# A two-layer graph network on one core: the second layer's first two groups gather from the finished part of the table, and TensorE adds the other rows

**Trace summary.** One profiled execution on the slowest core, in us unless ns is written; L12 is line 12 of the kernel. 1 busy time (PEld: TensorE's weight loads), 2 busy tenths in 40 slices (PEclk: granted clock), 3 DMA queues, 4 the chain that ended last, 5 costly groups with the idle time before them and its releaser, 6 DMA issues.

```text
span 2172.3 us, 33572 instructions
## 1 busy us (share of the span) xinstructions
PE 1614.6 (74%) x10597; PEld 1362.8 (63%) x10699; DVE 1318.4 (61%) x2134; ACT 536.3 (25%) x676; POOL 1594.5 (73%) x1675
## 2 busy tenths in 40 slices
PE   6999877887878878888866566676676776676675
PEld 5777666766767766776746555565665665665564
DVE  6988776676676666676633344455555455455567
ACT  4333322222222222222222122222222222222222
POOL 6777777777777777777567777777777777777775
PEclk8999999999999989989968877888787887877788
DMA  7333322222222222223222222222222222222221
GB/s 239 96 101 87 90 72 74 79 72 73 80 70 76 79 67 78 80 77 85 67 64 61 60 63 60 60 66 65 59 66 63 59 67 62 60 65 65 65 64 51
DMA packets 156041, 162.22 MB, mean 75 GB/s; under 512 B 62131, under 2 KB 127367, under 8 KB 155839
## 3 DMA queue, kind: packets, MB, share of 16 engines
q0 software_dynamic: 53184, 109.03, 19.0%
q1 hardware_dynamic: 70847, 36.90, 6.0%
q10 hardware_dynamic: 31936, 15.35, 2.5%
HBM read 142.35 MB, written 18.76 MB: 74 GB/s over the span
## 4 chain that ended last, share of the span: by engine, by line
POOL 54%; issue 27%; DMA 6%; DVE 5%; PE 5%; DVEq 1%; ACT 1%; POOLq 1%; ACTq 0%; SPq 0%
POOL gx L887 33%; POOL gx L805 17%; DMA gx<-x_table,ids_all 4%; POOL x1T L805 4%; PE ps L1366 2%; DVE mid L1994 1%; PE ps L1334 1%; DVEq L1954 1%; DVE mid L1999 1%; DVE mid L1996 0%; DMA x1n<-in_x_t 0%; DVE dot L1991 0%; DVE mid L1987 0%; POOLq L148 0%; DMA ids_all<-in_ids 0%
## 5 line engine op out<-in xcount | busy, mean ns | idle before, releaser
L887 POOL DMA_INDIRECT gx<-src_table,ids_all x831 | 793.5, 955 | 273.4 <-issue 265.9
L805 POOL DMA_INDIRECT gx<-x_table,ids_all x719 | 685.4, 953 | 228.7 <-issue 211.6
L1366 PE MATMUL ps<-onehot,mid 128*128 128x128 f32 x3324 | 394.6, 277 | 2.3 <-DVE acc L1958 1.8
L1366 PEld LDWEIGHTS ps<-onehot,mid 128*128 128x128 f32 x3324 | 386.7, 194 | 8.8 <-issue 5.7
L1334 PE MATMUL ps<-w,hid 128*128 128x128 f32 x1664 | 245.2, 310 | 172.6 <-DMA emb_in<-emb_d 104.3
L2285 DVE TENSOR_TENSOR mid<-ps,gx 128x1024 f32<-128x1024 f32 x103 | 126.1, 1224 | 365.3 <-DMA gx<-src_table,ids_all 364.6
L1594 PEld LDWEIGHTS ps<-bwin,onehot_t 128*128 128x128 f32 x1648 | 298.7, 280 | 56.9 <-issue 56.9
L1594 PE MATMUL ps<-bwin,onehot_t 128*128 128x128 f32 x1648 | 325.3, 378 | 0.0
L1581 PE MATMUL ps<-rel_in,ones_bf 1*128 1x512 bf16 x208 | 76.2, 452 | 331.9 <-DMA rel_in<-rel_d 289.5
L1334 PEld LDWEIGHTS ps<-w,hid 128*128 128x128 f32 x1664 | 236.7, 223 | 57.7 <-ACT hid L1011 55.0
L1932 DVE TENSOR_TENSOR onehot<-ps,rel 128x1024 f32<-128x1024 f32 x208 | 252.6, 1214 | 0.1
(11 more groups left out here) (245 smaller groups left out, 1644.1 us busy)
## 6 DMA issues: line engine op xcount, KB each, us to landing
gx<-src_table,ids_all POOLq DMA_INDIRECT x831, 2.6
gx<-x_table,ids_all POOLq DMA_INDIRECT x719
emb_in<-emb_d SPq DMA_DIRECT2D x208, 48.0 KB
bwin<-dst_table SPq DMA_DIRECT2D x104, 62.5 KB
emb_d<-onehot_t SPq DMA_DIRECT2D x39, 128.0 KB
emb_in<-emb_d SPq DMA_DIRECT2D x104, 32.0 KB
ids_all<-in_ids SPq DMA_DIRECT2D x200, 8.0 KB, 1.6
src_table<-onehot_t ACTq DMA_DIRECT2D x11, 256.0 KB
```

The lines of the kernel that those rows point to most:

```text
L805: pool.indirect_dma_start(out=rows[:, t, :], out_offset=None, in_=table, in_offset=bass.IndirectOffsetOnAxis(ap=ids_of(n, s)[:, t:t + 1], ...
L887: pool.indirect_dma_start(out=gx[s][:, t, :], out_offset=None, in_=src_table, in_offset=bass.IndirectOffsetOnAxis(ap=ids[s][:, t:t + 1], a ...
L1366: mm = pe.matmul(outs[c], mid[s][:, t, c * F:c * F + F], onehot[s][:, t, :], start=(t == 0), stop=(t == stop - 1))
```

**Starting point.**

- median of 3 runs: 2169.78 us (2164.22 to 2170.03)
- the profiled execution: 2174.05 us
- its span: 2172.3 us
- TensorE, share of the span: 74%
- TensorE weight loads: 63%
- VectorE: 61%
- ScalarE: 25%
- GpSimd: 73%
- mean granted TensorE clock: 0.869

**Reference program.**

```python
# layer 1: x <- layernorm(x + L0(x))
ss, vv = xs[senders], xv[senders]            # a gather of one row per edge
msg = segment_sum(w * (ss, vv, rhat), receivers)
x = layernorm(x + msg @ W_out / scale)

# layer 2: x <- layernorm(x + L1(x))
msg_in = concatenate([x[src], x[dst], edge_attr])
msgs = maximum(msg_in @ mW1 + mb1, 0) @ mW2 + mb2
agg = segment_sum(msgs, dst) / clip(cnt, 1)
upd = maximum(concatenate([x, agg]) @ uW1 + ub1, 0) @ uW2 + ub2 + x
return layernorm(x + layernorm(upd) * gamma + beta)
```

**Patch.** Layer 2's groups 0 and 1 (`OPEN_GROUPS`) no longer wait for the last five tiles. Their gathers read only the first 44 tiles of `src_table`: an index beyond them is out of bounds and writes nothing into its row, which was zeroed. For those rows TensorE multiplies one-hots of the edges' `src`, one for each of the five tiles, with the tables that lie in SBUF (`rest_tab`) and leaves the products in the PSUM banks to which the usual product of the group is then added. The edges' `src` of these two groups are turned once by TensorE in layer 1, stored as rows in DRAM, and read back to all partitions at the end of layer 1. Groups 0 to 7 of layer 2 rotate over four gather buffers instead of two; two of them lie in `rhat`. The ids of the first six groups are loaded during layer 1. The addition of `beta` to the last five tiles moves from GpSimd to VectorE. Some semaphores are shared to make room.

```diff
+RING2, RING2_GROUPS, OPEN_GROUPS = 4, 8, 2
+OPEN_TILE = REST[0][0]
+OPEN_TILES = SPARE - OPEN_TILE
...
+        ring2 = [rhat_flat[:, k * GROUP:(k + 1) * GROUP].rearrange("p (t f) -> p t f", f=F)
+                 for k in range(2)] + [gx[0][:], gx[1][:]]
...
+        src_wide = [mid[k][:, :, 0:F] for k in range(OPEN_GROUPS)]
+        open_onehot = [hrelu[1][:], hrelu[0][:]]
...
@@ SyncE, rest_phase
+                for k in range(OPEN_GROUPS):
+                    sp.wait_ge(seg_done, NG - 1 if k == NG % 2 else NG + 1)
+                    sp.dma_start(src_wide[k], src_d[k * TPG:(k + 1) * TPG, :].unsqueeze(
+                        0).broadcast_to([P, TPG, P])).then_inc(src_rows_in, 16)
...
@@ GpSimd
-            def keep_rest():
-                for j, (tile, k) in enumerate(REST):
-                    pool.wait_ge(x1_ready, REST_TILES[j])
-                    pool.tensor_tensor(x1n[:, tile:tile + k, :],
-                                       rest_y[:, REST_TILES[j] - k:REST_TILES[j], :],
-                                       along(beta[:], 1, k), ALU.add).then_inc(x1_kept, 1)
-                pool.wait_ge(x1_kept, len(REST))
-                pool.wait_ge(tab_stored[0], 16 * len(REST))
...
+                    early = isinstance(n, int) and n < RING2_GROUPS and not general
...
+                    open_rows = early and n < OPEN_GROUPS
+                    if early and n == OPEN_GROUPS:
+                        pool.wait_ge(mid_ready, NG + 1)
+                        pool.wait_ge(tab_stored[0], 16 * len(REST))
+                    if early and n >= RING2:
+                        pool.wait_ge(sums_ready, n - RING2 + 1)
+                    if not early and live(n - 2, NG):
                         pool.wait_ge(sums_ready, n - 1)
                         hold(pool)
...
+                        if open_rows:
+                            pool.indirect_dma_start(
+                                out=rows[:, t, :], out_offset=None,
+                                in_=src_table[0:OPEN_TILE * P, :], in_offset=index,
+                                bounds_check=OPEN_TILE * P - 1,
+                                oob_is_err=False).then_inc(rows_in, 16)
...
+            with pool.If(general == 0):
+                pool.wait_ge(side_stored, 32 * EARLY + 1)
+                pool.wait_ge(acc_cleared, 4)
+                gathers2(False)
...
@@ ScalarE, beside layer 1
+                if isinstance(n, int) and n == TAIL + 7:
+                    act.wait_ge(mid_ready, TAIL + 2)
+                    act.copy(rhat_flat[:, 0:OPEN_GROUPS * GROUP], zero[:, 0:1].broadcast_to(
+                        [P, OPEN_GROUPS * GROUP])).then_inc(acc_cleared, 1)
...
@@ TensorE, rest_phase
                 rest_tables(2)
+                open_sources()
+
+            def open_sources():
+
+                for g in range(OPEN_GROUPS):
+                    for k in range(OPEN_TILES):
+                        i = g * OPEN_TILES + k
+                        j = next(j for j, (_, count) in enumerate(REST)
+                                 if k < REST_TILES[j])
+                        first = REST_TILES[j] - REST[j][1]
+                        pe.wait_ge(tab_ready, max(j + 1, 2 if g == 0 else 3))
+                        pe.wait_ge(late_built, i + 1)
+                        for t in range(TPG):
+                            mm = pe.matmul(
+                                ps[:, 2 * g + t // 4, (t % 4) * F:(t % 4) * F + F],
+                                open_onehot[i % 2][:, t, :], rest_tab[j][:, k - first, :],
+                                start=(k == 0 and t % 4 == 0), stop=False)
+                        mm.then_inc(late_added, 1)
...
@@ TensorE, layer 2
+                        opened = not general and isinstance(n, int) and n - 1 < OPEN_GROUPS
...
                                            onehot_t[o][:, t * P:t * P + P], bwin[o][:],
-                                           start=True, stop=True)
+                                           start=not opened, stop=not opened or t % 4 == 3)
...
@@ VectorE, rest_phase
                 rest_norm(2)
+                dve.wait_ge(x1_ready, REST_TILES[-1])
+                dve.tensor_tensor(x1n[:, OPEN_TILE:SPARE, :], rest_y, along(beta[:], 1, OPEN_TILES),
+                                  ALU.add).then_inc(x1_kept, 1)
+                dve.wait_ge(src_rows_in, 16 * OPEN_GROUPS)
+                open_source(0)
+                dve.wait_ge(x1_kept, 1)
+                dve.wait_ge(x1t_mm, len(REST))
+                open_source(1)
                 dve.wait_ge(tab_mm, 4)
                 dve.tensor_copy(rest_tab[2][:, 1:2, :], quad(ps[:, 4, 0:F])).then_inc(x1t_kept, 1)
+                for i in range(2, OPEN_GROUPS * OPEN_TILES):
+                    dve.wait_ge(late_added, i - 1)
+                    open_source(i)
+
+            def open_source(i):
+                g, k = divmod(i, OPEN_TILES)
+                dve.tensor_scalar(open_onehot[i % 2], src_wide[g], open_nodes[:, k:k + 1], None,
+                                  ALU.is_equal).then_inc(late_built, 1)
```

More of the change, by code:

```diff
@@ L86 @@
 RING_LATE = (RING_GROUPS // 2 - RING_GROUPS // RING) * GROUP // TPG
+RING2, RING2_GROUPS, OPEN_GROUPS = 4, 8, 2
+RING2_LATE = (RING2_GROUPS // 2 - RING2_GROUPS // RING2) * GROUP // TPG
+L2_IDS = 6
 X_LOADS = ((0, 1), (1, 1), (2, 2), (4, 2), (6, 2), (8, 1), (9, 2), (11, 2))
@@ L219, in gnn_kernel @@
         b2_parts_d = dram("b2_parts_d", [1, 3 * F], BF16)
+        src_d = dram("src_d", [2 * TPG, P])
         v_parts_d = dram("v_parts_d", [1, 6 * F], BF16)
@@ L347, in gnn_kernel @@
             for k in range(RING - 2)]
+        rhat_flat = rhat[:].rearrange("p t c -> p (t c)")
+        ring2 = [rhat_flat[:, k * GROUP:(k + 1) * GROUP].rearrange("p (t f) -> p t f", f=F)
+                 for k in range(2)] + [gx[0][:], gx[1][:]]
+        src_cols, open_nodes = cnt_cols[:, 0:2 * TPG], cnt_cols[:, 2 * TPG:2 * TPG + OPEN_TILES]
+        src_turned = x1T[0:2 * TPG, 6112:6112 + P]
+        src_wide = [mid[k][:, :, 0:F] for k in range(OPEN_GROUPS)]
+        open_onehot = [hrelu[1][:], hrelu[0][:]]
         w_raw = dot[:].rearrange("p t k -> p (t k)")[:, 0:F]
@@ L353, in rows_of, with rows2_of, ids2_of @@
             return ring[n % RING] if isinstance(n, int) and n < RING_GROUPS else gx[s]
+        def rows2_of(n, s, general):
+            early = isinstance(n, int) and n < RING2_GROUPS and not general
+            return ring2[n % RING2] if early else gx[s][:]
+        def ids2_of(n, s):
+            return ids[IDS - L2_IDS + n] if isinstance(n, int) and n < L2_IDS else ids[s]
         def ids_of(n, s):
@@ L418, in gnn_kernel @@
         norm_sq, norm_ready, vprep = sem("norm_sq"), sem("norm_ready"), sem("vprep")
-        w0_split, w0_placed = sem("w0_split"), sem("w0_placed")
-        bias_split, bias_out, bias_in = sem("bias_split"), sem("bias_out"), sem("bias_in")
+        w0_split, parts_placed = sem("w0_split"), sem("parts_placed")
+        bias_split, bias_out = sem("bias_split"), sem("bias_out")
         lengths_in, emb_stored = sem("lengths_in"), pair("emb_stored")
@@ L465, in gnn_kernel @@
         seg2_done, acc2_add, acc2_all = sem("seg2_done"), sem("acc2_add"), sem("acc2_all")
-        relw2_step, win2_ready, win2_done = sem("relw2_step"), sem("win2_ready"), sem("win2_done")
-        cnt_in, inbias_out, inv_loaded, some_loaded = (
-            sem("cnt_in"), sem("inbias_out"), pair("inv_loaded"), pair("some_loaded"))
+        src_rows_in, late_built, late_added = (
+            sem("src_rows_in"), sem("late_built"), sem("late_added"))
+        inbias_out, inv_loaded, some_loaded = (
+            sem("inbias_out"), pair("inv_loaded"), pair("some_loaded"))
         cnt_ready, agg_ready, ph_mm, hu_ready, pu_mm = (
@@ L488, in gnn_kernel, with landed2 @@
         FINAL = RING_GROUPS // RING * 128
+        def landed2(n, s, r):
+            if isinstance(n, int) and n < RING2_GROUPS:
+                k, count = n % RING2, 128 * (n // RING2) + 128
+                return (gathered_ring[k], FINAL + count) if k < 2 else (gathered2[k - 2], count)
+            return gathered2[s], 128 * r + (128 - RING2_LATE)
         passed = sem("passed")
@@ L569, in _ @@
                 sp.dma_start(w0_all[2 * NB * b:2 * NB * b + 2 * NB, :],
-                             w0_part[:, k, :]).then_inc(w0_placed, 16)
+                             w0_part[:, k, :]).then_inc(parts_placed, 16)
             sp.wait_ge(bias_split, 5)
@@ L577, in _ @@
             for q in range(4):
-                sp.dma_start(b2p[:, q, :], parts).then_inc(bias_in, 16)
+                sp.dma_start(b2p[:, q, :], parts).then_inc(parts_placed, 16)
             def rows(x):
@@ L599, in load_edges @@
                     m = n + IDS_AHEAD
+                    if m == IDS:
+                        sp.wait_ge(dprep, 13)
                     sp.wait_ge(*landed(m - IDS, s, r))
@@ L635, in load_edges @@
                     for k in range(2):
```

(94 more changed lines are left out.)

19 lines of the change are left out of this document (8 added, 11 removed).

**After the run.** Change in run time: -0.78%.

| | median, us | range, us |
|---|---|---|
| before | 2167.38 | 2164.22 to 2170.03, 4 runs |
| after | 2151.43 | 2150.26 to 2152.67, 4 runs |

The ratio is 0.9922, with a 95% interval of 0.9909 to 0.9934 (the quotient of the two medians is 0.9926): the changed kernel is 16 us (0.8%) faster. Against 19 later runs of the kernel before, with a median of 2168.43 us, it is 17 us.

A forecast was written before the change was run, and what follows sets the result against it. The prediction took layer 2 to be bound by GpSimd's gathers; 20 us gained, less 6 for a stop and 2 for catching up, made 12 us and a forecast of 2158 us, between 2150 and 2173.

The forecast's parts named there:

- What bounds the kernel: Layer 2: GpSimd's 831 gathers of 0.955 us, about 0.3 us between two, so 10 us a group of eight.
- The 20 us that can be gained: Between the layers: 16 gathers fill GpSimd's hole, group 2 starts near 1094 instead of 1114.5 us, 20 us at most.
- Two or three slow blocks, 22 to 24 us in all: TensorE's ten one-hot products: 3.8 us each at the low clock, then 1.9 us at the high one, ending near 1112.
- About 8 us more: After the products: spreading window numbers, the one-hot and the first sum take about 8 us, first sum near 1120.
- A stop of 6 us: Before group 4 of layer 2: GpSimd wants the buffer at about 1114 us and stops 6 us for the first sum.
- the dearer gather: Groups 0 and 1 of layer 2: the bounds check might make a gather dearer, leaving a few us gained; no price.
- 2 us for catching up: Up to group 8: TensorE takes about 5.5 us a group at the high clock, 8.4 at the low; 2 us allowed.
- The sum: Whole kernel: 20 - 6 - 2 = 12 us gained, giving 2158 us.
- The way to the slower side: TensorE stays at the low clock: ten blocks take 38 us, first sum at 1136, about 2176 us; slower had chance 0.10.

**Why the gain came, and why it was larger than predicted.**

**The main cause.** GpSimd's row of gathers sets the time, and between the layers it stood still for 22 us. The change put 16 gathers of about 1.3 us into that hole. With the same kernel, but the first group held back until the last table rows were stored, the time was that of the kernel before (ratio 1.0003, 0.9992 to 1.0013), against 0.9922 with the hole filled. Holding it back alone made the passage between the layers 19.4 us longer and the kernel 18.8 us. Against the kernel before, group 4 of layer 2 starts 48.0 us after layer 1's last gather instead of 63.3: these 15.3 us are most of the 16 to 17 that the medians differ by.

**What bounds the kernel: right.** Gathers at 0.955 us and 0.3 us between two of them, before and after. What was saved in the passage was still there at the end: groups 4 to 8 follow at 10 us a group, and layer 2's last gather comes 16.7 and 19.4 us earlier than in the two traces of the kernel before, counted from layer 1's last.

**The 20 us that can be gained: right.** Group 2 starts 20.5 us earlier, counted from layer 1's last gather.

**"Two or three slow blocks, 22 to 24 us in all": too high.** The prediction took the clock of layer 2's start, where TensorE waits most of the time and 16 instructions took 3.78 us. The ten blocks took 18.03 us, 1.80 us each, at a granted clock of 1.00 from 1085 to 1103 us. This is the high level, 2.4 GHz. The clock was still high when the four instructions ahead of the products began at 1084.68 us, and with products waiting the engine had no pause behind them. They took 0.71 us, in all four runs that have the products. In the run without the products and in both traces of the kernel before, the same four took 1.17 to 1.22 us, nearly all of it at the low level, after the same 1.38 us of idle time; why the clock fell there in these three and not in the other four is not shown. The pace of a block is one of the terms that were mis-sized, by 4 to 6 us. The Trainium skill, "TensorE: Matmul & The Clock Gate", section "Part 1: The HAM clock gate", ties the clock to how busy the engine has been. By that rule, the trace agrees: the clock stayed high through 18.03 us of work without a gap, and fell near 1106.6 us, in the second of two idle times of 2.34 and 1.54 us.

**"About 8 us more" to the first sum: too low.** It took 10.5 us, from 1103.26 to 1113.80 us. 2.34 us of them are TensorE's idle time at the entry of layer 2, for which the profile shows no releaser, and after that pause and one of 1.54 us the first block ran at the low level again (granted clock 0.50 from 1108.7 to 1116 us), 3.78 us instead of 2.05.

**A stop of 6 us: it was 3.** GpSimd stood idle for 3.29 us before group 4, where 0.3 is the usual. The blocks were shorter than assumed, and GpSimd came later than assumed, since 2.2 us had gone into dearer gathers of groups 2 and 3. The prediction named the dearer gather only for the bounds check of groups 0 and 1 and gave it no price. The check costs 0.05 us a gather (1.00 against 0.95), 0.8 us for all 16, and is a part of the 20.5 us already. Groups 2 and 3 have no check; what they lost comes from VectorE: gathers that ran beside its one-hots took up to 1.48 us. With eight of the ten one-hots left out the gathers of groups 2 and 3 took 0.94 to 0.96 us, yet the stop grew to 5.08 us and the time stayed (ratio 0.9927 against 0.9922). Both costs lie on the same wait for TensorE, so they do not add up. With the products left out too, the stop was gone and the ratio was 0.9897: the added work takes back 6 us.

**2 us for catching up: nothing.** Once behind, TensorE had work waiting, ran at the high clock, and took 4.75 us a group (1119.21 to 1123.96 us) where GpSimd takes 10; the prediction had 5.5 for it. The long ring, four buffers for the first eight groups, is what gave it that time: with four buffers for the first four groups only, GpSimd stopped for 14.31 us and the ratio was 0.9982, three quarters of the gain lost. The prediction took the ring as given and did not price it.

**The sum.** Predicted were 20 - 6 - 2 = 12 us; the passage gave 20.5 - 2.2 - 3.0 = 15.3. The time forecast, 2158 us, was 6.6 us too high. Of that, 3.3 us are these terms. 1.8 us are a pause that the prediction had no term for: behind group 4, GpSimd pauses for 2.1 us instead of 0.3 once in 14 groups, seven times in both traces of the kernel before and six times in the changed kernel, whose loop of gathers has ten groups written out ahead of it instead of two. 1.4 us lie in the kernel before, whose median was 2169.78 us at first and 2168.43 us over 19 later runs. Against these 19, passage and pause together give 17.1 us, and 17.0 were measured. In the run with the first group held back the passage was 4.1 us longer than before and the pause was saved too, which gives 2.3 us more; 1.8 were measured. With four buffers for the first four groups only, the passage gave 4.3 us and no pause was saved; 3.7 were measured.

**The way to the slower side** was that TensorE stays at the low clock, ten blocks in 38 us. The 18.03 us rule it out for this kernel.

**What stays open.** Two traces of the kernel before differ by 2.2 us in the place of layer 1's last gather, and the changed kernels' lie up to 2.4 us below the lower of them. Whether a part of that is the change's could not be told. That GpSimd's pauses of 2.1 us come with its loop fits their shifted place, but was not tested by itself. Nor were the 2.34 us pause at the entry of layer 2 and the clock just ahead of the products taken apart.

**What to carry to other kernels.**

When one engine's issue rate sets the time, look for the holes in its row and ask which of its work is already possible there; the few rows that are not ready can be added by another engine from SBUF. What that engine then owes comes due when the first buffer is wanted back, so give the bound engine enough buffers to run on: the same hole was worth 4 us without the long ring, and 16 with it. Price the added matmuls at the clock of an engine that has a queue of work, and before optimizing a side cost, see whether it ends in the same wait as a larger one.

**What the runs showed of the hardware.**

- A VectorE `tensor_scalar` with f32 operands in SBUF holds up the indirect DMAs that GpSimd issues. Beside one-hots of 0.75 us, gathers took up to 1.48 us instead of 0.94; with these one-hots left out they took 0.94 to 0.96. Not every overlap cost something: the one that began at 1094.36 us left the gather of 1094.45 us at 0.94. Operations that read PSUM, as the sums at L2386, left the gathers at 0.94 us. The Trainium skill, "SBUF — State Buffer", section "SBUF: two separate sides", tells of a port pair that VectorE and GpSimd share under an exclusive lock, so that GpSimd can't write descriptors while VectorE runs in a two-port mode. The trace agrees in kind: the added time of a gather, up to 0.54 us, stayed below the 0.75 us of the operation beside it. That one gather began inside a one-hot and lost nothing is left unexplained by it, and no run here shows in which mode the one-hots ran.
- An indirect gather with a bounds check, about a tenth of whose rows are skipped (5 of 49 node tiles, an estimate for random sources), took GpSimd 1.00 us instead of 0.95. Skipping rows made it no cheaper to issue. The target is not what made it dearer: gathers into the same `rhat` without the check took 0.94 us.
- In a long row of gathers GpSimd paused for about 2.1 us once in 112 gathers (142 to 144 us), and the profile names no releaser. The number of groups written out ahead of the loop shifted the pauses, and with that how many fell into the kernel.
